# A two-layer relational graph network and an attention layer on one core: relational passes that sum plain rows per destination and relation

**Trace summary.** How to read it: one execution, slowest core, us unless ns; L and a number is a source line. 1 busy time by engine, 2 the same in 40 slices (tenths; PEclk the granted TensorE clock), 3 DMA queues, 4 the chain that set the end, 5 groups by cost and what they waited for, 6 DMA issues and landing times. The chain is left out here.

```text
span 12472.1 us, 223990 instructions
## 1 busy us (share of the span) xinstructions
PE 7173.7 (58%) x34895; PEld 6002.6 (48%) x34896; DVE 5381.4 (43%) x11675; ACT 4194.0 (34%) x12473; POOL 8883.2 (71%) x9431
## 2 busy tenths in 40 slices
PE   3744444444445864444444444556777777777777
PEld 1334343443444543334344333445666666666666
DVE  7832222222223641111111111454767666766777
ACT  2522222222222222222222222224444444444442
POOL 0167777777777767777777777767777777777776
PEclk8855555555556975555555555668989899988998
DMA  8622222222222532222222222337888888888887
GB/s 244 204 63 55 55 55 55 55 55 55 55 54 74 188 126 55 55 55 55 55 55 55 55 54 53 83 100 189 237 233 238 237 235 234 238 235 232 237 239 208
DMA packets 957346, 1595.06 MB, mean 128 GB/s; under 512 B 320083, under 2 KB 523748, under 8 KB 949364
## 3 DMA queue, kind: packets, MB, share of 16 engines
q0 software_dynamic: 309312, 675.79, 21.9%
q1 hardware_dynamic: 410498, 602.71, 15.6%
q10 hardware_dynamic: 236312, 304.74, 7.9%
HBM read 1213.26 MB, written 367.45 MB: 127 GB/s over the span
## 5 line engine op out<-in xcount | busy, mean ns | idle before, releaser
L782 POOL DMA_INDIRECT p_g<-ytab,p_i x6100 | 5758.9, 944 | 1927.3 <-issue 1796.9
L1304 POOL DMA_INDIRECT a_g<-xlw,a_i x3125 | 2981.7, 954 | 995.1 <-issue 881.3
L713 PE MATMUL p_pg<-p_v,p_oh 128*128 x6120 | 1335.1, 396 | 1485.7 <-ACT p_v L901 1456.7
L901 ACT ACTIVATE p_v<-p_g,wgt_all 128x128 f32<-128x128 f32 x6100 | 1920.6, 389 | 714.8 <-issue 671.4
L713 PEld LDWEIGHTS p_pg<-p_v,p_oh 128*128 128x128 f32 x6120 | 1196.7, 294 | 1643.0 <-issue 1632.8
L889 ACT ACTIVATE p_i<-rel_all 128x5 int32 (+1 forms) x1250 | 260.1, 208 | 4668.7 <-DMA p_g<-ytab,p_i 4651.6
L713 PE MATMUL p_pt<-p_v,p_oh 128*128 x4200 | 976.9, 416 | 1206.6 <-ACT p_v L901 1189.6
L713 PEld LDWEIGHTS p_pt<-p_v,p_oh 128*128 128x128 f32 x4200 | 875.6, 313 | 1305.8 <-issue 1305.8
L651 DVE TENSOR_TENSOR p_oh<-p_cols,local 128x640 f32<-128x640 f32 x1460 | 1196.4, 820 | 32.1 <-issue 1.6
L1775 PE MATMUL a_px<-a_g,ident 128*128 x1450 | 734.0, 592 | 755.7 <-SPq L1358 661.8
L1764 PE MATMUL a_pg<-a_v,a_into 128*128 128x132 f32 x7000 | 988.1, 292 | 123.0 <-DVE A L1689 45.8
(11 more groups left out here) (257 smaller groups left out, 9873.8 us busy)
## 6 DMA issues: line engine op xcount, KB each, us to landing
a_xj<-xjw ACTq DMA_DIRECT2D x725, 330.0 KB
xjw<-a_g SPq DMA_DIRECT2D x625, 330.0 KB
p_spr<-ytab SPq DMA_DIRECT2D x12800, 0.5 KB
a_dst<-in_dst_dram SPq DMA_DIRECT2D x625, 320.0 KB
p_acr<-ytab ACTq DMA_DIRECT2D x6400, 0.5 KB
p_g<-ytab,p_i POOLq DMA_INDIRECT x6100
ytab<-steps POOLq DMA_DIRECT2D x98, 640.0 KB, 3.6
ytab<-src_i SPq DMA_DIRECT2D x98, 640.0 KB
```

What stands on the lines that cost most here:

```text
L713: last = t.matmul(pg[b][:, 0:width], onehot[(at + k) % LOOK][:, q * P:(q + 1) * P], V[:, ds(to + q * width, width)], start=(q == 0), stop= ...
L782: pool.indirect_dma_start(gbuf[k][:, q * D:(q + 1) * D], None, rows, bass.IndirectOffsetOnAxis(ap=stage[k][:, q:q + 1], axis=0)).then_inc( ...
L901: to_v = a.activation(V[:, c:c + D], rows, ACT.Copy, scale=wgt[:, ds(G * g + q, 1)])
L1304: pool.indirect_dma_start(gbuf[k][:, q * W:(q + 1) * W], None, xlw, bass.IndirectOffsetOnAxis(ap=stage[k][:, q:q + 1], axis=0)).then_inc(s ...
```

**Timings so far.**

| | us |
|---|---|
| median of 3 executions | 12479.94 |
| lowest, highest | 12471.04, 12481.38 |
| profiled execution, its span | 12473.94, 12472.1 |

**Task.**

```python
def _rgcn_layer(x, src, dst, edge_type, w_rel, root, bias):
    seg = dst * NUM_REL + edge_type                      # NUM_REL = 10
    sums = segment_sum(x[src], seg, num_segments=N * NUM_REL)
    cnt = segment_sum(ones, seg, num_segments=N * NUM_REL)
    mean = (sums / maximum(cnt, 1.0)[:, None]).reshape(N, NUM_REL, -1)
    return einsum('nrd,rdo->no', mean, w_rel) + x @ root + bias

edge_type = argmax(edge_attr_42[:, 16:26], axis=1)
h = maximum(_layernorm(x), 0.0)
h = relu(_rgcn_layer(h, src, dst, edge_type, w_rel1, root1, b1))
x = x + _rgcn_layer(h, src, dst, edge_type, w_rel2, root2, b2)
h = maximum(_layernorm(x), 0.0)
x = x + gat(h)      # xj = (h @ W_l)[src], xi = (h @ W_r)[dst], scores of 4 heads,
                    # softmax over the edges of a destination, weighted sum of xj, bias
```

**Change tried.** The tables now hold plain rows: the normalised input for the first pass, the hidden state for the second, with a column of ones behind the 128 features. A window is twelve nodes with ten relations each, so 120 sums; there are 1,050 windows (105 tiles of ten), and 1,680 steps in a pass instead of 724. In each step one instruction builds the one-hot of 128 x 600, five matmuls of 120 x 129 sum rows and counts, and VectorE adds them to the running sum, which is stored to DRAM (`partial`, 120 rows of 129 floats) in every step. From round 64 of 168 (a round is ten steps) a tile of 120 nodes is read back in each round: VectorE divides by the counts, TensorE turns ten blocks and multiplies them with the relation's weights, and the result is added and goes on to the next stage as before. All 3,125 tiles are fetched by GpSimd; the row-by-row fetches and ScalarE's weighting are gone. The scans that counted edges are gone from the prologue, which also reads only two of the 25 blocks of attributes; the rest are read and reduced in rounds 0 to 45 of pass 1. In pass 2, VectorE also makes the indices that the attention pass needs, and the reciprocal root of the layer norm is made per tile instead of per four tiles. The attention pass keeps its work.

```diff
+WN = 12
+KW = WN * NREL
+WT = 10
+TN = WN * WT
+QT = -(-N // TN)
+NW = QT * WT
+UN = 10
+QSTEPS = -(-(GROUPS + NW - 1) // UN) * UN
+QCOLS = -(-(QSTEPS + UN) // P)
+QPLANE = QCOLS * P
+WCOLS = -(-NW // P)
+QROUNDS = QSTEPS // UN
+READ_AT = 64
...
+QSLOTS = 10
+FREED = 5
+QLOOK = 5
...
-    ytab2 = nc.dram_tensor("ytab2", (NT * P, NREL * D), F32, kind="Internal").ap()
+    htab = [nc.dram_tensor(f"htab{k}", (QT * TN, W), F32, kind="Internal").ap() for k in range(2)]
+    partial = nc.dram_tensor("partial", (QSTEPS, KW * W1), F32, kind="Internal").ap()
+    qstep_dram = nc.dram_tensor("qstep_dram", (2 * QPLANE + WCOLS * P,), I32, kind="Internal").ap()
...
-    src_dram = nc.dram_tensor("src_dram", (P, CE), I32, kind="Internal").ap()
...
+            def part(self, dve, n, h, step):
+                v = nc.vector
+                a = ea[h].rearrange("p (e a) -> p e a", a=ATTR)[:, :, EMB:EMB + NREL]
+                vv = self.vote[:, :].rearrange("p (e r) -> p e r", r=NREL)
+                before = 10 * n + 5 * h + step
+                if step == 0:
+                    gate(dve, "dve", (self.s_ea[h], 32 * n + 32))
+                if not isinstance(before, int) or before > 0:
+                    gate(dve, "dve", (self.s_op, before))
+                if step == 0:
+                    v.tensor_reduce(self.top[:, :], a, AX, ALU.max).then_inc(self.s_op, 1)
+                if step == 1:
+                    v.tensor_tensor(vv, a, self.top[:, :].rearrange("p (e a) -> p e a", a=1).to_broadcast([CH, EB, NREL]),
+                                    ALU.is_equal).then_inc(self.s_op, 1)
+                if step == 2:
+                    v.engine_nop().then_inc(self.s_used, 1)
+                    v.tensor_tensor(vv, vv, self.falling[:, :].rearrange("p (a r) -> p a r", a=1).to_broadcast([CH, EB, NREL]),
+                                    ALU.mult).then_inc(self.s_op, 1)
+                if step == 3:
+                    v.tensor_reduce(self.top[:, :], vv, AX, ALU.max).then_inc(self.s_op, 1)
+                if step == 4:
+                    v.tensor_scalar(self.rel[:, h * EB:(h + 1) * EB], self.top[:, :], -1.0, float(NREL), ALU.mult,
+                                    ALU.add).then_inc(self.s_op, 1)
...
+                        for b in range(NB):
+                            sp.wait_ge(s_hn, b + 1)
+                            sp.dma_start(htab[0][b * BT * TN:(b + 1) * BT * TN, :].rearrange("(i p) w -> p i w", p=TN),
+                                         hb[b % 2][:, :].rearrange("p (i w) -> p i w", w=W)).then_inc(s_out[b % 2], 16)
+                            if b in (9, 10):
+                                sp.wait_ge(rels.s_used, b - 8)
+                                rels.fetch(sp, 1, b - 9)
...
-                        for r in range(NREL):
-                            link(v.tensor_scalar(isrel[:, 0:CE], relc[:, :], float(r), None, ALU.is_equal))
-                            link(v.tensor_copy(isrel[:, CE:CE + 1], carc[:, 1, r:r + 1]))
-                            link(v.tensor_tensor_scan(fwd, same[:, :], isrel, carc[:, 0, r:r + 1], ALU.mult, ALU.add))
-                            link(v.tensor_tensor_scan(bwd[:, ::-1], same[:, 1:CE + 1][:, ::-1], fwd[:, 0:CE][:, ::-1], fwd[:, CE:CE + 1],
-                                                      ALU.mult, ALU.max))
-                            link(v.copy_predicated(tot, isrel[:, 0:CE].bitcast(I32), bwd))
...
+                        stats(0)
+                        for b in range(NB):
+                            if b + 1 < NB:
+                                stats(b + 1)
+                            inverse(b)
+                            more(b)
...
+        def tile_at(j, c, lag):
+            m = c - READ_AT - lag
+            if c < READ_AT:
+                return None, 0, 0, False, False
+            n = 2 * j + m
+            here = not isinstance(n, int) or 0 <= n < QT
+            later = not isinstance(n, int) or n >= 2
+            return n, m % 2, j + m // 2, here, later
...
+                        def group(g, k):
+                            gate(pool, "pool", (s_free, g + 1))
                             for q in range(G):
-                                if k == SLOTS - 1 and q == G - 1 and by_rows(turn, r) is not None:
-                                    continue
                                 pool.indirect_dma_start(
-                                    gbuf[k][:, q * D:(q + 1) * D], None, rows,
+                                    gath[:, (k * G + q) * W:(k * G + q + 1) * W], None, table,
                                     bass.IndirectOffsetOnAxis(ap=stage[k][:, q:q + 1], axis=0)).then_inc(s_g[k], 16)
+                        with pool.Fori(0, GROUPS // QSLOTS) as i:
+                            for k in range(QSLOTS):
+                                group(QSLOTS * i + k, k)
+                        for k in range(GROUPS % QSLOTS):
+                            group(GROUPS - GROUPS % QSLOTS + k, k)
...
-                            for c in range(0, P, LOADED):
-                                at = load(sp, SP_, spidx[b], c, LOADED, KEYS)
-                                for e in range(LOADED):
-                                    sp.dma_start(sprow[b][c + e:c + e + 1, :].bitcast(U8),
-                                                 octets[ds(at[e], ROW)].rearrange("(a d) -> a d", a=1)).then_inc(s_spr[b], 16)
...
-                                    single = by_rows(turn, r) if k == SLOTS - 1 and q == G - 1 else None
-                                    if single is not None:
-                                        who, b, filled = single
-                                        gate(act, "act", ((s_spr if who == "sp" else s_acr)[b], 16 * P * filled))
-                                        rows = (sprow if who == "sp" else actrow)[b][:, :]
-                                    to_v = a.activation(V[:, c:c + D], rows, ACT.Copy, scale=wgt[:, ds(G * g + q, 1)])
...
+                        def release(m, k, upto):
+                            gate(act, "act", (s_pe, count_q(upto)))
+                            a.activation(stage[k][:, :], src_i[:, ds(G * m + G * QSLOTS, G)], ACT.Copy).then_inc(s_free, 1)
+                        def groups(i, n, peel):
+                            if peel:
+                                upto = [None] * FREED + list(load(act, ACT_, qdone, 0, n - FREED, QSTEPS))
+                            else:
+                                upto = load(act, ACT_, qdone, QSLOTS * i - FREED, n, QSTEPS)
+                            for k in range(n):
+                                gate(act, "act", (s_g[k], 16 * G * (i + 1)))
+                                act.sem_inc(s_here, 1)
+                                if not (peel and k < FREED):
+                                    release(QSLOTS * i + (k - FREED), (k - FREED) % QSLOTS, upto[k])
...
+                        def read(n, odd, later, k, offset):
+                            if k == 0 and later:
+                                gate(sp, "sp", (s_t, 3 * n - 3))
+                            sp.dma_start(S[odd][k * WN:(k + 1) * WN, :],
+                                         partial.rearrange("s f -> (s f)")[ds(offset, SLOT)].rearrange("(n f) -> n f", n=WN)).then_inc(s_sr[odd], 16)
+                        def body(j, c, chunk, early, steps_on=True):
+                            i = at_round(j, c)
+                            n, odd, half, here, later = tile_at(j, c, 0)
+                            if here:
+                                offsets = load(sp, SP_, qlast, WT * n, WT, QTOP)
+                            for k in range(UN):
+                                if steps_on:
+                                    sp.wait_ge(s_acc, UN * i + (k + 1))
+                                    sp.dma_start(partial[ds(UN * i + k, 1), :].rearrange("a (p f) -> (a p) f", f=W1),
+                                                 acc[k % QLOOK][:, :]).then_inc(s_st[k % QLOOK], 16)
+                                elif here and k == 0:
+                                    sp.wait_ge(s_acc, QSTEPS)
+                                if here:
+                                    read(n, odd, later, k, offsets[k])
+                                if chunk and k == 6 and not (isinstance(j, int) and j + 3 >= CT):
+                                    gate(sp, "sp", (rels.s_used, 2 * j + c + 1))
+                                    rels.fetch(sp, j + 3, c)
+                                then.sync(sp, j, c, k)
...
+                        def match(s, k, gp1):
+                            v.scalar_tensor_tensor(onehot[k][:, :].rearrange("p (t n) -> p t n", t=G),
+                                                   key_f[:, ds(within(gp1 * G - G, TILES - G), G)].rearrange("p (t a) -> p t a", a=1).to_broadcast([P, G, KW]),
+                                                   qbase[:, ds(s, 1)],
```

(178 more changed lines are left out.)

1196 lines of the change are left out of this document (480 added, 716 removed).

**Estimate beforehand.** The prediction took GpSimd's gathers to bound the relational passes. Its terms, 12,480 - 445 (prologue) + 190 (gathers) + 30 (handovers) + 60 (near tie), gave 12,315 us; it predicted 12,320, between 12,170 and 12,750.

**Outcome.** Slower: a run takes 1.2% more time than it did.

The changed kernel took 12,620.49 us (median of 6 executions, 12,615.43 to 12,627.98) against 12,471.10 us before (6 executions, 12,467.75 to 12,481.38): 1.0119 times the time, 95% interval 1.0105 to 1.0132, so 150 us slower. The profiled execution took 12,627.54 us, its span is 12,625.7 us.

The account below looks back on a forecast made before the run.

Parts of the forecast that it names:

- the prologue: Before pass 1: without scans, weights, most attributes and the ten-fold table, first gather at about 230 us, not 675: minus 445.
- lengthened gathers: Relational passes: no term for longer gathers; each gather priced at 1.25 us, 0.94 of work and 0.30 of issue.
- the handovers: Ends of passes: new tail of five rounds per pass, and a table complete before the next pass, plus 30 us.
- the near tie of VectorE with the gathers: Late rounds of pass 2: VectorE's 23 us against a round of 23.3, over 104 rounds, plus 60 us.
- attention: Attention pass: expected to stay as it was, with no term in the sum.
- The bound: Relational passes: nothing holds GpSimd back, so the passes end with their gathers, about 3,810 us each before the change.
- The 150 gathers: Relational passes: 75 more gathers per pass on GpSimd at 1.25 us, plus 190 us for two passes.
- VectorE's round in pass 2: Late rounds: 15 us of steps, attributes 3 to 4, division, PSUM copies, thirteen root steps of 0.16: 23 us.
- TensorE's step: Each step of a pass: five matmuls at about 0.23 us apiece, 1.2 us of the step's 2.33.
- The strongest way to be slower: VectorE's chain sets the rounds: 26 us in both passes gives about 13,180 us; 25 in late rounds near 12,610.

**Why the prediction was wrong.**

A time of 12,320 us was forecast, with 0.70 for faster; 12,620 us came, inside the range but on the other side of 12,471. By the forecast's own terms: the prologue gave 114 us less, lengthened gathers put at nothing cost 148, the handovers 37 more than their 30, the near tie of VectorE with the gathers about 71 for its 60, and attention, put at nothing, 12.

**The bound was right.** GpSimd's gathers were said to set the relational passes, and they do in the whole of pass 1, at 1.249 us each when nothing disturbs them; in the late rounds of pass 2 VectorE's chain took over. The 150 gathers that went back from the other queues to GpSimd were put at 190 us; 150 times 1.249 is 187.

**The gain in the prologue was overrated.** The first gather was expected at 230 us; it starts at 344, so 331 us were gained and not 445. The estimate named what was removed and priced nothing that stays. VectorE's work is small (91 us of the 344), and TensorE's is 188. Much of the rest is waiting in a ring: VectorE, ScalarE and TensorE go through fifteen batches in one fixed order each, with the tables in between, and a wait of one holds the next batch of all. Waits from 20 to 285 us (total, times, longest):

```profile
ACT t_h L506 <- DVE t_rs L387: 139.9, 13, 27.4
...
DVE t_st L377 <- DMA t_x<-in_x_dram: 59.7, 7, 15.8
DVE qbase L408 <- PE t_psum L591: 52.4, 3, 17.5
```

The last 60 us hold some 11,000 single words of step tables; with their stores moved ahead the first gather stayed at 347 us, since they held up the rest of the prologue there by some 30 us. What the ring alone costs was not tried, nor what TensorE's granted clock of 0.50 from 100 us on costs; so why 114 us of the gain were missing stays open in part.

**Gathers were taken to cost what they cost before, and that missed 148 us.** Nothing in the forecast let VectorE touch GpSimd's own time, though the kernel before already had gathers of up to 1.95 us in its attention pass, beside scans of two tensors in SBUF. But the new division of a tile is a 1.49 us instruction with two operands in SBUF, and a gather that starts during it takes up to 2.2 us in place of 0.94: 200 gathers in the 210 late rounds (the second part of a pass, where each round of ten steps also finishes a tile), 137 us in all. Beside the attribute instructions of pass 1, also with two operands in SBUF, 45 gathers were longer by 10.5 us in all; no run took that apart. With nothing but the reciprocals moved to PSUM, the division took as long as ever, the mean gather fell from 968 to 946 ns, pass 1 became 69 us shorter, and the kernel took 12,549 us. The Trainium skill states the rule in "SBUF — State Buffer", Who interferes with whom: a VectorE instruction with two SBUF inputs contends with a GpSimd instruction that reads SBUF, as its second input comes through the shared read interface. By that rule, the trace agrees: a gather, which reads its row numbers from SBUF, was held for 0.7 us on average, while one-hots of 0.84 us with one operand in PSUM held none of the 2,235 that began during them. The same section reports a probe in which `tensor_tensor` did not stall descriptor generation; these indirect gathers, issued by GpSimd, were held by one, and the measurement decides.

**VectorE's round in pass 2 was priced too low.** It was put at 23 us, against 23.3 that the gathers leave, with 60 us for the near tie. It was 24.75. (The terms that the forecast named add up to 18.2 us in pass 1 and 20.3 and four short operations in pass 2; the rest of its 20 and 23 was allowance.) VectorE's busy time was 17.4 us of the 24.75. The forecast left out 2.3 us in each round for loading ten register values and 2.3 us of waiting for TensorE, which does a tile's matmuls between two steps, and it took root steps (the thirteen small instructions of the layer norm's reciprocal root) at their 0.16 us where each costs 0.3 with the wait for the one before. As VectorE was over the gathers' pace, the steps fell behind them: 19 us of stalls, and a last step 89 us behind the last gather where pass 1 has 37. That is 71 us, not far from the 60 allowed: the size of the loss was met with a round that was wrong. With two of three Newton steps left out, the round fell to 24.05 us, the lag to 38 us and the kernel to 12,551 us. So the handover to the next stages, forecast to grow by 30 us in all, grew by 119, the 52 us of that lag included: 29 at the end of pass 1, 90 at the end of pass 2.

**TensorE's step was mispriced.** Five matmuls were put at 1.2 us, by taking each record for a matmul; but a matmul of 32-bit floats leaves two records here, so at the 0.235 us a record of the kernel before a step needs 2.35 us, all of the 2.33 that it has. The forecast did not name the granted clock, which rose from 0.54 to 0.85 while the engine was busier: a step's matmuls took 1.47 us on average (4,941.2 us in 3,360 steps), and TensorE did not set the pace. In the late rounds of pass 2 the clock still fell to 0.50 for a time (from 7090.7 to 7093.3 us, after 3.7 us in which TensorE did nothing), and 152 of 880 steps there took over 2.2 us. What part of VectorE's waits comes from that was not tried.

**The strongest way to be slower was named, and its number came near by luck.** It said that VectorE's chain might set the rounds, with 25 us a round in the late part of both passes giving 12,610. That happened in pass 2 alone; the rest of the 12,620 is a shorter gain in the prologue and longer gathers, neither of them in that sum. In pass 1 VectorE's chain did not show: the late rounds took 24.1 us, and fell to 23.4 once the gathers in them were no longer held.

The main cause of the outcome, then: the shorter prologue gave 331 us; 187 of them went into 150 more gathers on the engine that bounds the passes; and the 144 us that were left were more than lost to VectorE, in two ways: 148 us by which its instructions held up gathers, and about 71 us by which its chain was slower than the gathers in pass 2. The rest are 67 us of handovers beyond that lag (64 remain when both causes are removed) and 12 us in attention. Both ways are shown by the kernel with both edits, reciprocals in PSUM and one Newton step (a part of the computation left out): 12,411 us, 0.9953 times the kernel before (0.9936 to 0.9969). Each edit alone gave 72 and 69 us, and the two together 210, since in pass 2 shorter gathers are worth nothing as long as VectorE sets the pace, and a faster VectorE is worth only the way down to the longer gathers.

**What to carry to other kernels.**

When an engine is at its limit by issuing, look at what the change puts beside it, not only at what it puts on it: here one operand of an instruction on another engine, moved from SBUF to PSUM, was worth 72 us at the same busy time. Price the round of an engine that works in order by the intervals from one instruction's start to the next, register loads and waits included, and not by busy time: 17.4 us busy was 24.75 us of round. And where two limits lie 3% apart, test the edits together as well as alone, for each hides the other's gain.

**What the runs showed of the hardware.**

A gather that starts while VectorE runs an instruction with both operands in SBUF can take 2.2 us instead of 0.94; with the division's second operand in PSUM it took 0.94. One load of ten register values from SBUF kept VectorE from issuing for 2.29 us (median of the late rounds of pass 2). Some 11,000 stores of single words filled the DMA engines for about 40 us at the end of the changed kernel's prologue, at 13 GB/s (285 to 325 us), and moved ahead they did so too, with other loads beside them, at 20 to 51 GB/s (200 to 260 us). TensorE's granted clock was 0.53 to 0.54 in the passes before, where the engine was busy 0.44 of the time, and 0.85 to 0.88 in the late rounds after, at 0.75 busy: of its two levels, 1.2 and 2.4 GHz, mostly the lower before and mostly the upper after. One step of five matmuls in the kernel before, and one in the changed kernel (timelines; two records for each matmul):

```profile
1998.45 2.50 PE L713 MATMUL p_pt<-p_v,p_oh 128*128 x10 [3.69 <-ACT p_v L901]
```

```profile
7095.89 1.26 PE L902 MATMUL p_pg<-p_g,p_oh 128*120 x10
```

That is 2.50 us a step at a granted clock of 0.50, the lower level, and 1.26 at 1.00, the upper.
